# Chunked attention: a new order of scores, maxima and turned scores in every engine's chunk

## The edit

All engines' lists are re-ordered; no arithmetic is added or removed. TensorE starts a chunk with `scores(n + 2)`, spread among `products(n)`; `shift_turn(n + 2)` moves from the end of the chunk to its middle, and the first `scores_turned(n + 1)` from the start of the chunk to behind `inter_turn(n)`, with the other three spread over the rest. VectorE takes all four maxima first, then `heads_low`, then `maximum_parts`; ScalarE's list follows, with `shift(n + 2)` behind the second exponential. The turned maxima use PSUM bank 1 instead of 0.

```diff
@@ -1137,7 +1137,7 @@
 STACK = TERMS * 2 * HD
 SHIFTED = STACK + 4
 Q_KIND, K_KIND = (0, 1, 0), (0, 0, 1)
-TURN_HEADS, TURN_INTER, TURN_OUT, TURN_SHIFT, TURN_PIECE = 0, 1, 0, 0, (2, 1, 2, 1)
+TURN_HEADS, TURN_INTER, TURN_OUT, TURN_SHIFT, TURN_PIECE = 0, 1, 0, 1, (2, 1, 2, 1)
 V_PIECE, MEANS_PIECE, PART_PIECE = (0, 2), (1, 3), (0, 2)
 
 
@@ -1418,24 +1418,25 @@
                         if j == 3 and k in PART_PIECE:
                             keys_high(b + 2, PART_PIECE.index(k))
 
-                if nxt:
-                    probs(n + 1, r, 0)
-                    probs(n + 1, r, 1)
                 if not start:
                     heads_high(n - 1)
                 inter_turned(n)
+                if nxt:
+                    probs(n + 1, r, 0)
                 piece(0)
                 if nxt:
-                    probs(n + 1, r, 2)
+                    probs(n + 1, r, 1)
+                if far:
+                    shift(n + 2)
                 piece(1)
                 if nxt:
+                    probs(n + 1, r, 2)
+                piece(2)
+                if nxt:
                     probs(n + 1, r, 3)
+                piece(3)
                 if nxt:
                     inter(n + 1)
-                piece(2)
-                if far:
-                    shift(n + 2)
-                piece(3)
                 if j == 0 and not last:
                     nm.root(act, b + 2, s)
 
@@ -1605,12 +1606,12 @@
                             keys_low(b + 2, PART_PIECE.index(k))
 
                 if far:
-                    maximum(n + 2, 0)
-                    maximum(n + 2, 1)
+                    for k in range(4):
+                        maximum(n + 2, k)
                 if not start:
                     heads_low(n - 1)
                 if far:
-                    maximum(n + 2, 2)
+                    maximum_parts(n + 2)
                 piece(0)
                 if j:
                     output(n - 1, j - 1, s, i)
@@ -1618,13 +1619,10 @@
                     output(n - 1, TPB - 1, 1 - s, i)
                 inter_heads(n)
                 piece(1)
-                if far:
-                    maximum(n + 2, 3)
-                    maximum_parts(n + 2)
                 if nxt:
                     inter(n + 1)
+                piece(2)
                 heads(n)
-                piece(2)
                 piece(3)
                 if not last:
                     if j == 0:
@@ -1829,40 +1827,39 @@
                         if j in (2, 3) and k in PART_PIECE:
                             project(b + 2, j - 2, PART_PIECE.index(k))
 
+                if far:
+                    scores(n + 2, b2, j2, s2, 0)
+                    scores(n + 2, b2, j2, s2, 1)
+                products(n, b, j, s, 0)
+                if far:
+                    scores(n + 2, b2, j2, s2, 2)
+                products(n, b, j, s, 1)
+                if not start:
+                    heads_turn(n - 1)
+                if far:
+                    scores(n + 2, b2, j2, s2, 3)
+                inter_turn(n)
                 if nxt:
                     scores_turned(n + 1, j1, s1, 0)
-                products(n, b, j, s, 0)
-                if far:
-                    scores(n + 2, b2, j2, s2, 0)
-                if nxt:
-                    scores_turned(n + 1, j1, s1, 1)
-                if far:
-                    scores(n + 2, b2, j2, s2, 1)
-                if not start:
-                    heads_turn(n - 1)
-                inter_turn(n)
-                products(n, b, j, s, 1)
                 piece(0)
-                if far:
-                    scores(n + 2, b2, j2, s2, 2)
                 if not start:
                     output(n - 1)
                 if nxt:
-                    scores_turned(n + 1, j1, s1, 2)
+                    scores_turned(n + 1, j1, s1, 1)
                 inter_products(n, b, j, s)
+                if far:
+                    shift_turn(n + 2)
                 products(n, b, j, s, 2)
-                if far:
-                    scores(n + 2, b2, j2, s2, 3)
                 piece(1)
                 if nxt:
+                    scores_turned(n + 1, j1, s1, 2)
                     if j == TPB - 1:
                         pe.wait_ge(sem["km_ready"], DC * (b + 2))
                     inter_scores(n + 1, j1, s1)
+                piece(2)
+                if nxt:
                     scores_turned(n + 1, j1, s1, 3)
                 products(n, b, j, s, 3)
-                piece(2)
-                if far:
-                    shift_turn(n + 2)
                 piece(3)
 
             def body(i, last):
@@ -1870,7 +1867,7 @@
 
                     b0, n0 = 2 * i, 2 * i * TPB
                     pending[TURN_SHIFT] = (sem["mt_ready"], n0 + 2)
-                    pending[TURN_INTER] = (sem["at_ready"], n0)
+                    pending[TURN_OUT] = (sem["y_ready"], n0 - 1)
                     pending[TURN_PIECE[PART_PIECE[1]]] = (sem["k_lo"], DC * (b0 + 2))
                 for s in range(2):
                     b = 2 * i + s
```

## The computation

```python
q, k, v = proj(wq, bq), proj(wk, bk), proj(wv, bv)        # (B, H, C, T, D)
s_intra = einsum('bhctd,bhcsd->bhcts', q, k) * scale
intra = einsum('bhcts,bhcsd->bhctd', softmax(s_intra), v) # inside a chunk
s_inter = einsum('bhctd,bhjd->bhctj', q, k.mean(axis=3)) * scale
s_inter = where(causal, s_inter, -inf)                    # chunk means, j <= c
inter = einsum('bhctj,bhjd->bhctd', softmax(s_inter), v.mean(axis=3))
out = einsum('bse,fe->bsf', intra + inter, wo) + bo
```

## Baseline

| | before |
|---|---|
| time, median of 3 | 2516.7 us (2514.2 to 2517.28) |
| the profiled execution: its time, its span | 2516.85 us, 2515.1 us |
| mean granted TensorE clock | 0.852 |
| busy: TensorE matmul, weight load | 2184.6 us (87%), 1945.9 us (77%) |
| busy: VectorE, ScalarE, GpSimd | 1450.2 us, 784.3 us, 459.3 us |
| turned scores of attention, first to last start | 903.1 to 1661.0 us |

### Profiler output for the unedited kernel

The page is one execution under the profiler, slowest core; times in us unless marked ns, Lnnn a source line. Parts: engine busy times, 40 slices in busy tenths (PEclk is TensorE's granted clock), DMA queues, the critical chain, the costliest instruction groups (busy, mean ns, idle before and its releaser), DMA issues. The chain is left out here.

```text
span 2515.1 us, 36935 instructions
## 1 busy us (share of the span) xinstructions
PE 2184.6 (87%) x12660; PEld 1945.9 (77%) x12660; DVE 1450.2 (58%) x3005; ACT 784.3 (31%) x1354; POOL 459.3 (18%) x346
## 2 busy tenths in 40 slices
PE   6997999999999378787777878757997999999997
PEld 4876888888888267777776868756886888888886
DVE  6763777776775444433434433227764777677774
ACT  6332333333332122222222221116332333333332
POOL 0001233223222300100101001000010322322332
PEclk9998999999999656666666665558998999999999
DMA  7223444444442422313313312017124444444442
GB/s 244 48 30 83 115 123 115 112 115 122 109 113 56 114 66 53 87 33 85 80 39 71 86 38 70 16 48 217 25 35 104 116 113 119 117 112 110 126 112 34
DMA packets 152789, 226.96 MB, mean 90 GB/s; under 512 B 24625, under 2 KB 99953, under 8 KB 152433
## 3 DMA queue, kind: packets, MB, share of 16 engines
q1 hardware_dynamic: 119664, 182.68, 25.9%
q0 software_dynamic: 33024, 43.01, 10.1%
HBM read 170.06 MB, written 63.44 MB: 93 GB/s over the span
## 5 line engine op out<-in xcount | busy, mean ns | idle before, releaser
L115 PEld LDWEIGHTS f_e_o<-f_w_part,f_e_h_part 128*128 128x128 f32 x3072 | 405.4, 190 | 29.7 <-DVE f_e_h_part L384 8.8
L115 PE MATMUL f_e_o<-f_w_part,f_e_h_part 128*128 128x256 f32 x3072 | 414.0, 285 | 7.5 <-DVE f_e_h_part L384 7.5
L115 PE MATMUL f_e_g<-f_xth,f_w_part 128*128 128x512 f32 x1024 | 373.0, 405 | 21.2 <-PEq L141 21.2
L115 PE MATMUL f_e_u<-f_xth,f_w_part 128*128 128x512 f32 x1024 | 361.7, 394 | 0.0
L361 ACT ACTIVATE f_e_gelu<-f_e_g 128x512 f32<-128x512 f32 x256 | 153.9, 601 | 615.0 <-PE f_e_g L115 615.0
L368 DVE TENSOR_TENSOR f_e_h<-f_e_gelu,f_e_u 128x512 f32<-128x512 f32 x256 | 175.5, 685 | 259.4 <-ACT f_e_gelu L361 169.7
L994 DVE TENSOR_TENSOR f_w_part<-f_w_raw,f_w_part 128x768 fp32r<-128x768 f32 x248 | 236.2, 952 | 71.9 <-ACT f_w_part L953 71.8
L1533 DVE TENSOR_REDUCE at_minus_max<-at_scores 128x4 f32<-128x512 f32 x128 | 88.2, 692 | 313.4 <-PE at_scores L1740 313.4
L1757 PE MATMUL at_scores_t<-at_q_stack,at_k_stack 100*128 100x128 f32 x512 | 124.0, 386 | 156.9 <-DMA at_q_stack<-at_minus_max_t 154.1
L1757 PEld LDWEIGHTS at_scores_t<-at_q_stack,at_k_stack 100*128 100x128 f32 x512 | 112.6, 296 | 172.9 <-DMA at_q_stack<-at_minus_max_t 91.4
L115 PEld LDWEIGHTS f_e_g<-f_xth,f_w_part 128*128 128x128 f32 x1024 | 194.9, 190 | 58.5 <-issue 21.6
(11 more groups left out here) (212 smaller groups left out, 3402.8 us busy)
## 6 DMA issues: line engine op xcount, KB each, us to landing
f_w_raw<-in_expert_w SPq DMA_DIRECT2D x248, 384.0 KB, 3.1
at_q_stack<-q_rows SPq DMA_DIRECT2D x24, 512.0 KB, 8.5
at_k_stack<-k_rows SPq DMA_DIRECT2D x192, 64.0 KB, 5.7
table<-f_p_xn SPq DMA_DIRECT2D x16, 512.0 KB, 5.0
q_rows<-at_q_part SPq DMA_DIRECT2D x32, 256.0 KB, 2.6
k_rows<-at_k_part SPq DMA_DIRECT2D x32, 256.0 KB, 3.3
f_p_x<-in_x SPq DMA_DIRECT2D x8, 512.0 KB, 5.6
x_after_ffn<-f_s_y POOLq DMA_DIRECT2D x8, 512.0 KB, 6.2
```

Of the source, the lines that this page charges most:

```text
L115: ins = pe.matmul(out, lhs[a], rhs[b], start=first and n == 0, stop=last and n == 2, skip_group_check=True)
```

## Measured

New time over old: 0.934, so faster.

The changed kernel takes 2349.66 us (2346.46 to 2355.22 in 4 runs) against 2516.99 us before (2514.2 to 2517.32 in 4 runs). The ratio is 0.934, with a 95% interval of 0.9321 to 0.9359. (The profiled executions differ by 161.6 us, the medians by 167.3.)

What follows compares the result with a forecast made beforehand. The prediction took TensorE to set the pace in attention. From 2516.7 us it took 154 for the DMA wait and added 31 for new small waits, with high-clock share unchanged: about 2394 us, range 2330 to 2455.

Steps and rivals of the forecast that it cites:

- the direction: Whole kernel: faster by over 0.2% with a chance of 0.91, within 0.2% 0.03, slower 0.06.
- the wait: In attention, TensorE's wait for the DMA of the maxima, once a chunk, goes whole: -154 us.
- two thirds of a chunk: In attention, TensorE work between transpose and use of the maxima: over 10 us, where the chain needs 5.2.
- The term for new small waits: In attention, TensorE waits for first products behind VectorE's heads and scores behind maxima: 1 us on 31 chunks, +31 us.
- The step that failed: TensorE's clock: the share of high clock in busy time was taken as unchanged, adding no term to the sum.
- The danger named for the other side: In attention, small matmuls hold the clock at 0.50 throughout: 186 us lost, about 2580 us; chance of slower 0.06.
- Its price of 6 us a chunk: Under a clock held at 0.50, about 6 us of each chunk run at full speed would take 12.

## Review

### Why the prediction was right on the direction and the wait, and missed the clock

The cause of the gain is that TensorE no longer stands still once a chunk for the DMA of the turned maxima. That ended 154.1 us of waits, and it raised the granted clock in what remained, so that the same matmuls took 521.0 us instead of 601.2 in the attention stage.

That the wait would go whole was right: of 154.1 us none was left. In the new order the later use alone (maxima still turned at the end of the chunk) left none of it, in a kernel of 2366.3 us, and the earlier turn alone (used at the start of the next chunk) left 4.1 us, in one of 2335.2 us. Either half of the lead covers the chain of copy and DMA; the prediction's "two thirds of a chunk" was more than was needed. The Trainium skill, page "DMA: Bandwidth & Descriptors", section "Rules for kernel authors", says to issue a DMA early and wait on its semaphore late. The traces agree: 154.1 us of waits before, none after.

The term for new small waits was too small. It was put at 31 us, 1 us a chunk, and came to 74.2: idle time other than for that DMA went from 2.8 us (156.9 less 154.1) to 77.0 in the stage. Both kinds had been named: products behind the heads of the chunk before came to 31.9 us in 22 waits, and scores behind maxima to 31.3 us in only 7. It is the size of the latter that wasn't foreseen: they aren't spread over chunks, and six of the seven are of 4.5 us and stand once a block, where VectorE normalises a coming block first.

The step that failed is the one on the clock: "I take the share of high clock in busy time as unchanged". It had reason for doubt, as the clock also fell where TensorE was never idle, and in this it was right: in the stage the clock fell 28 times before the change and 29 times after. But it took from this that standing still didn't matter. By the traces' records of clock and matmuls, TensorE was busy at full speed for 115.2 of 601.1 us before, a share of 0.19, and for 205.9 of 521.0 us after, a share of 0.40. Before, it also stood still for 62.3 us at full speed, over a third of all the time that it had at that level. Four kernels, the order of the lists before and after the change each with and without the wait, settle it (attention stage; idle is length less busy). In the old order the wait was dropped and its DMA wrote a spare tile; in the new one the wait was put back right behind the step that turns the maxima.

| order | wait for the DMA | busy us | idle us | granted clock | kernel us |
|---|---|---|---|---|---|
| old | yes | 601.2 | 156.9 | 0.62 | 2517.0 |
| old | no | 526.5 | 38.5 | 0.69 | 2331.3 |
| new | yes, put back in mid-chunk | 615.5 | 190.5 | 0.63 | 2563.4 |
| new | no | 521.0 | 77.0 | 0.71 | 2349.7 |

Taking the wait away lowers busy time by 74.7 us in the old order and by 94.5 in the new; changing the order at the same state of the wait moves it by +14.3 or -5.5. In the old order without the wait the weights hold other values; the pair in the new order differs in that one wait alone. So the clock followed the standing still, not the mix of matmuls. Nor does the busy time need another cause: multiplied by the mean clock over it, it comes to 358 to 364 us in all six kernels measured. One wait shows how it happens. In the kernel with the wait put back TensorE stood still from 1300.23 us, the clock of the stretch from 1301.50 to 1303.00 us was 0.54 after 1.00 in the one before, and the work that came next ran at 0.50.

The Trainium skill, page "TensorE: Matmul & The Clock Gate", section "HAM oscillation — how this bites in real kernels", describes a matmul loop that waits for a DMA in each round and starts each round at half rate. The trace agrees for the wait: before the change the clock was 0.50 in the first stretch with matmuls behind one, at 1207.50 us.

The sum, set right: -154.1 for the wait, +74.2 for new waits, -80.1 for the clock, -160.0 us in the stage. The forecast was -154, +31 and 0, that is -123, and the kernel became 167 us faster. Both misses were large, of opposite sign, and partly cancelled, so it is in part luck that the forecast of 2394 us came within 44 us. The danger named for the other side, that the clock would stay at half speed throughout, didn't come about: its mean in the stage rose to 0.71. Its price of 6 us a chunk was too high as well, as only 115.2 us, 3.6 a chunk, of the busy time before ran at full speed.

Why the kernel with the late turn has 10.6 us more busy time (531.6) than the changed one, at 0.69, no run here tells.

### What to carry to other kernels

The wait of TensorE that came back each chunk had two prices here: the wait, and the slower clock behind it. In the old order 118.4 us less idle time (156.9 to 38.5) made the stage 193 us shorter, 1.6 us for each, so size such a change with the clock in the sum. And try each half of the lead by itself: with all other lists in the new order, turning the maxima in mid-chunk with their use left at the chunk's start took 2335.2 us, less than the change's 2349.7. Whether the old order with that one move would do as well was not run.

### What was not expected of the hardware

Idle time isn't all that sets the clock. Of the 28 falls of the clock in the stage before the change 22 came while TensorE stood still, and of the 29 after it 13. Without the wait the old order had 38.5 us of idle time in 565 us and yet a mean clock of 0.69. Before the change the clock fell from full speed in the stretch from 1222.50 us (0.83) although TensorE had been busy 1.50 of 1.50 us in every stretch since 1209.00. The stretches on either side (length, busy time of PE, PEld, DVE, ACT and POOL, granted clock, DMA share, GB/s):

```profile
1221.00:1222.50 1.50, 1.50 (x16) 1.50 (x15) 0.68 (x2) 0.16 (x1) 0.00 (x0) 1.00 0.00 0
...
1224.00:1225.50 1.50, 1.50 (x8) 1.32 (x6) 1.14 (x4) 0.00 (x0) 0.00 (x0) 0.50 0.00 0
```

The matmuls just ahead were of 68, 17, 256 and 32 columns. Which property of the work brings it down there, the runs don't tell.
